# Mixture of experts on Trainium2: the second product in four 64x64 tiles of the array, and the bias products of a half put in one group

### What does this kernel compute?

```python
perm = (logits == jnp.max(logits, axis=-3, keepdims=True)).astype(x.dtype)
permuted = jnp.einsum('bntd,bntes->bnesd', grouped, perm)
inner = jax.nn.relu(jnp.einsum('bnesd,esdf->bnesf', permuted, W1) + b1)
result_permuted = jnp.einsum('bnesf,esdf->bnesd', inner, W2) + b2
result = jnp.einsum('bnesd,bntes->bntd', result_permuted, perm)
x = x + jnp.tanh(g_ffn[0]) * result
```

### What does the change do?

W2, the hidden values and the routing choices are laid out so that the experts of a group g (4 sets s of 32 rows each) share a column of `w2T`. Each product of the quarter now holds two experts, block-diagonal in a 64x64 tile. Four such tiles follow each other, and the two row tiles write different banks. A quarter thus has 64 products in place of 32, each of 64 rows, 64 columns of weights and 128 columns streamed. `hidden_wide` has two buffers, each half as large. In `sums` all 16 bias products of a half stand ahead of the wait for the transposes, and the 32 scatter products behind it. W2 is read in contiguous runs of 64 elements (256 B) where it was 128 (512 B), the choices of a block are loaded by 8 DMAs where it was one, b2 likewise. In the second part only the order of the experts changes, with the layout of the loads of W1 and b1.

```diff
-    w1_v = a["L0_ffn_W1"].rearrange("(r g) s (p t) f -> p r (g s) (t f)", r=4, t=DT)
+    w1_v = a["L0_ffn_W1"].rearrange("g s (p t) f -> p (g s) (t f)", t=DT)
...
-    w2_v = a["L0_ffn_W2"].rearrange("(r g) s (q y t) f -> r q y (g s) (t f)", r=4, q=4, t=YT)
+    w2_v = a["L0_ffn_W2"].rearrange("g s (q t y e) f -> s q t y g (e f)", q=4, t=2, e=2)
...
-        wide = sb("hidden_wide", [P, NJ, 4, GB])
+        wide = [sb(f"hidden_wide{n}", [P, NG, 2, GB]) for n in range(2)]
...
+        def in_order():
+
+            for c, e, i in itertools.product(range(CB), range(2), range(2)):
+                first = S * KG * c + 2 * i + e
+                yield 64 * c + 32 * e + KG * i, slice(first, first + S * (KG - 1) + 1, S)
...
                 def load_choices(k):
-                    sp.dma_start(choices[:, :], scratch["choices"][:, bass.ds(k * TB, TB)]).then_inc(choices_in, 16)
+                    for to, es_rows in in_order():
+                        sp.dma_start(choices[to:to + KG, :], scratch["choices"][es_rows, bass.ds(k * TB, TB)]).then_inc(choices_in, 16)
...
-                    for half in range(2):
-                        js = slice(half * NJ // 2, (half + 1) * NJ // 2)
-                        dve.wait_ge(w2_in[2 * q + half], 64)
-                        dve.transpose(w2T[:, js, q * QW:(q + 1) * QW].rearrange("p j (y t) -> p j t y", t=YT),
-                                      w2_raw[:, q, js, :, :]).then_inc(w2_turned, 1)
+                    for t in range(2):
+                        dve.wait_ge(w2_in[2 * q + t], 64)
+                        for e in range(2):
+                            at = q * QW + t * QP + e
+                            ins = dve.transpose(w2T[:, :, at:at + QP - 1:2], w2_raw[:, q, t, :, e, :])
+                        ins.then_inc(w2_turned, 1)
...
-                        for i in range(JG):
-                            j = g * JG + i
-                            mm = pe.matmul(ps[:, g % RING, i * QW:(i + 1) * QW], wide[:, j, :, :].rearrange("p r n -> p (r n)"),
-                                           w2T[:, j, q * QW:(q + 1) * QW], start=True, stop=True)
-                        mm.then_inc(down, 1)
+                        for x in range(KB):
+                            for c in range(CB):
+                                g = KG * c + KB * (n // 2) + x
+                                for i in range(2):
+                                    at = slice(64 * i, 64 * i + 64)
+                                    mm = pe.matmul(ps[64 * c:64 * c + 64, (n + i) % RING, x * QW:(x + 1) * QW],
+                                                   wide[par][at, g, :, :].rearrange("p e n -> p (e n)"),
+                                                   w2T[at, g, q * QW:(q + 1) * QW], start=True, stop=True)
+                                    if x == KB - 1 and c == CB - 1:
+                                        mm.then_inc(down, 1)
...
-                    pe.wait_ge(turned, ev(k, 4, 2 * h + 1))
...
-                            acc = sum_bank(i)[:, o, :]
-                            t = 2 * i + o
-                            who = permR[:, t * P:(t + 1) * P]
-                            pe.matmul(acc, who, b2H[:, at], start=True, stop=False)
-                            pe.matmul(acc, who, b2L[:, at], start=False, stop=False)
+                            who = permR[:, (2 * i + o) * P:(2 * i + o + 1) * P]
+                            pe.matmul(sum_bank(i)[:, o, :], who, b2H[:, at], start=(o == 0), stop=False)
+                            pe.matmul(sum_bank(i)[:, o, :], who, b2L[:, at], start=False, stop=False)
+                    pe.wait_ge(turned, ev(k, 4, 2 * h + 1))
+                    for i in range(PAIRS):
+                        for o in range(2):
                             for g in range(P // G):
-                                mm = pe.matmul(acc[g * G:(g + 1) * G, :], who[:, g * G:(g + 1) * G].bitcast(F32),
-                                               answers[:, h, :, t * (P // G) + g, :], start=False, stop=True)
+                                t = 2 * i + o
+                                n = t * (P // G) + g
+                                mm = pe.matmul(sum_bank(i)[g * G:(g + 1) * G, o, :], permR[:, n * G:(n + 1) * G].bitcast(F32),
+                                               answers[:, h, :, n, :], start=False, stop=(o == 1))
                         mm.then_inc(summed, 1)
```

More of the change, by code:

```diff
@@ L3 @@
 from contextlib import ExitStack
+import itertools
 import numpy as np
@@ L898, in experts_up @@
         chosen = [sb(f"chosen{n}", [P, EB, N]) for n in range(2)]
-        w1 = [sb(f"w1_{n}", [P, 4, JB, DT, F]) for n in range(2)]
+        w1 = [sb(f"w1_{n}", [P, EB, DT, F]) for n in range(2)]
         hidden = [sb(f"hidden{n}", [P, JB, N]) for n in range(2)]
@@ L941, in load_w1 @@
                 def load_w1(k, par):
-                    for r in range(4):
-                        sp.dma_start(w1[par][:, r, :, :, :].rearrange("p j t f -> p j (t f)"),
-                                     w1_v[:, r, bass.ds(k * JB, JB), :]).then_inc(w1_in[par], 16)
+                    for j in range(JB):
+                        sp.dma_start(w1[par][:, 4 * j:4 * j + 4, :, :].rearrange("p e t f -> p e (t f)"),
+                                     w1_v[:, bass.ds(k * EB + 4 * j, 4), :]).then_inc(w1_in[par], 16)
                 for f in range(FILLS):
@@ L952, in _ @@
                 with nc.allow_non_contiguous_dma(reason="b1 as columns"):
-                    b1_v = a["L0_ffn_b1"].rearrange("(r g) s f -> r f (g s)", r=4)
-                    for r in range(4):
-                        sp.dma_start(b1[r * F:(r + 1) * F, :], b1_v[r]).then_inc(b1_in, 16)
+                    b1_v = a["L0_ffn_b1"].rearrange("g s f -> s f g")
+                    for s in range(4):
+                        sp.dma_start(b1[s * F:(s + 1) * F, :], b1_v[s]).then_inc(b1_in, 16)
                 sp.dma_start(scratch["choices"], permT_all[:, :]).then_inc(choices_out, 16)
@@ L1039, in _ @@
                     dve.wait_ge(perm_turned, t + 1)
-                    src = ps[:, 4 + t % 4, 0:P // 2].bitcast(F16).rearrange("p (r k j) -> p r k j", r=4, j=JB)
-                    dst = perm[:, t, :].rearrange("p (k r j) -> p r k j", r=4, j=JB)
-                    dve.tensor_copy(dst, src).then_inc(perm_copied, 1)
+                    dve.tensor_copy(perm[:, t, :], ps[:, 4 + t % 4, 0:P // 2].bitcast(F16)).then_inc(perm_copied, 1)
                 def one(k, par):
@@ L1094, in up @@
                     for j in range(JB):
-                        for r in range(4):
-                            mm = pe.matmul(ps[r * F:(r + 1) * F, 4 + j, 0:N], w1[par][:, r, j, t, :], chosen[t % 2][:, r * JB + j, :],
+                        for s in range(4):
+                            mm = pe.matmul(ps[s * F:(s + 1) * F, 4 + j, 0:N], w1[par][:, 4 * j + s, t, :], chosen[t % 2][:, 4 * j + s, :],
                                            start=(t == 0), stop=(t == DT - 1))
@@ L1112, in experts_down @@
 def experts_down(nc, sh, a, scratch, out):
-    ES, F, N, DT, C, G = sh.ES, sh.F, sh.N, sh.DT, sh.C, sh.G
-    NJ = ES // 4
+    ES, F, N, C, G, S = sh.ES, sh.F, sh.N, sh.C, sh.G, sh.S
+    NG = ES // S
+    CB = 2
+    KG = NG // CB
+    KB = 4
     GB = 32
@@ L1124, in experts_down @@
     TB = GB * G
-    JG = 4
     QW = C // 4
     HW = C // 2
-    YT = QW // 32
-    FQ = NJ // JG
+    QP, HP = QW // 2, HW // 2
+    FQ = ES // 4 // KB
     RING = 4
@@ L1136, in experts_down @@
     hid_v = scratch["hidden"].rearrange("j p n -> p j n")
+    b2_v = a["L0_ffn_b2"].rearrange("g s d -> (g s) d")
     with ExitStack() as es:
@@ L1143, in sem @@
             return es.enter_context(nc.semaphore(name))
[L1145 to L1150, removed]
-        wide = sb("hidden_wide", [P, NJ, 4, GB])
+        w2T = sb("w2T", [P, NG, C])
+        answers = sb("answers", [P, 2, HP, GB, 2])
+        w2_raw = answers[:, :, :, :, :].rearrange("p h d n e -> p (h d n e)").rearrange("p (q t g e f) -> p q t g e f", q=4, t=2, g=NG, e=2)
+        stage = sb("stage", [P, 2, QP, 32, 2])
+        hid = sb("hid", [P, NG, GB])
+        wide = [sb(f"hidden_wide{n}", [P, NG, 2, GB]) for n in range(2)]
+        quarters, pieces = sb("pieces32", [P, 4]), sb("pieces64", [P, 2])
         choices = sb("choices", [P, TB], F16)
@@ L1157, in experts_down @@
         b2 = x2[:, PAIRS - 1, :, :].rearrange("p a d -> p (a d)")
-        pieces = sb("pieces32", [P, 4])
         g_raw, gate = sb("g2_raw", [P, 1]), sb("gate2", [P, 1])
@@ L1163, in experts_down @@
         g_in, b2_in = sem("g_in"), sem("b2_in")
-        masks, gate_done = sem("masks32_made"), sem("gate2_done")
+        gate_done = sem("gate2_done")
         w2_turned = sem("w2_turned")
@@ L1167, in experts_down @@
         hid_in, choices_in = sem("hid_in"), sem("choices_in")
-        wide_made = sem("wide_hidden_made")
+        masks, wide_made = sem("masks32_made"), sem("wide_hidden_made")
```

(99 more changed lines are left out.)

### Where does the old version spend its time?

The page is one execution under the profiler, slowest core; times in us unless marked ns, Lnnn a source line. Parts: engine busy times, 40 slices in busy tenths (PEclk is TensorE's granted clock), DMA queues, the critical chain, the costliest instruction groups (busy, mean ns, idle before and its releaser), DMA issues. The chain is left out here.

```text
span 1935.4 us, 42752 instructions
## 1 busy us (share of the span) xinstructions
PE 1838.4 (95%) x16576; PEld 1621.6 (84%) x16576; DVE 1169.0 (60%) x2088; ACT 742.9 (38%) x1459; POOL 507.5 (26%) x545
## 2 busy tenths in 40 slices
PE   8999999999999999999999999997499958999998
PEld 6899999899999999899999999996387847777776
DVE  4666676666676666666666666654144448445554
ACT  2343443344343443434343443432144423444443
POOL 0233232422333232432324222331133111111110
PEclk9999999999999999999999999997799989999999
DMA  5122322222222322223222222212942267333333
GB/s 190 52 71 87 105 88 70 75 94 103 76 70 82 105 92 70 70 91 104 84 70 79 97 103 70 70 39 74 282 126 66 66 132 155 104 104 103 103 103 120
DMA packets 173460, 185.98 MB, mean 96 GB/s; under 512 B 42656, under 2 KB 137376, under 8 KB 169248
## 3 DMA queue, kind: packets, MB, share of 16 engines
q1 hardware_dynamic: 173376, 184.74, 31.7%
HBM read 135.16 MB, written 49.55 MB: 95 GB/s over the span
## 5 line engine op out<-in xcount | busy, mean ns | idle before, releaser
L479 POOL TENSOR_TENSOR ctxL<-ctx_raw,ctxH 125x512 fp32r<-125x512 f32 x192 | 253.5, 1354 | 36.7 <-ACT ctxH L567 36.7
L1386 PE MATMUL ps_down<-w2T,hidden_wide 128*128 128x128 f32 x1792 | 210.5, 281 | 29.1 <-DVE w2T L1322 22.9
L1386 PEld LDWEIGHTS ps_down<-w2T,hidden_wide 128*128 128x128 f32 x1792 | 207.3, 197 | 36.8 <-DVE w2T L1322 23.9
L727 PE MATMUL ps<-probsTL,ctxH 125*128 125x224 f32 x768 | 216.4, 282 | 0.0
L495 ACT ACTIVATE probs<-ps,exp_shift 128x750 f32<-128x750 f32 x64 | 56.7, 887 | 403.8 <-DVE exp_shift L600 403.8
L729 PE MATMUL ps<-probsTH,ctxH 125*128 125x224 f32 x768 | 210.8, 275 | 0.0
L728 PE MATMUL ps<-probsTH,ctxL 125*128 125x224 f32 x768 | 210.2, 274 | 0.0
L1304 ACT ACTIVATE stage<-ps_down 128x512 f32<-128x512 f32 x224 | 138.5, 625 | 179.8 <-PE ps_down L1386 168.9
L472 POOL TENSOR_TENSOR x<-x,out_bias_row 128x512 f32<-128x512 f32 x64 | 81.1, 1290 | 452.7 <-DMA x<-in_x 444.7
L1341 DVE STREAM_TRANSPOSE answers<-stage 128x4096 f32<-128x4096 f32 x28 | 126.6, 4527 | 85.9 <-ACT stage L1304 85.8
L727 PE MATMUL ps<-ctxTL,atH 128*96 128x376 f32 (+1 forms) x512 | 172.6, 337 | 0.9 <-DVE x L637 0.9
(11 more groups left out here) (140 smaller groups left out, 4151.1 us busy)
## 6 DMA issues: line engine op xcount, KB each, us to landing
ctx_raw<-in_ctx SPq DMA_DIRECT2D x32, 1500.0 KB
x_pairs<-x_scratch SPq DMA_DIRECT2D x56, 256.0 KB, 3.4
out<-x_pairs SPq DMA_DIRECT2D x56, 256.0 KB, 2.5
tok<-halves_scratch SPq DMA_DIRECT2D x3, 3584.0 KB, 29.3
xn<-in_x SPq DMA_DIRECT2D x32, 256.0 KB, 3.1
x<-in_x SPq DMA_DIRECT2D x32, 256.0 KB, 4.4
x_scratch<-x SPq DMA_DIRECT2D x32, 256.0 KB, 2.0
halves_scratch<-token_halves SPq DMA_DIRECT2D x32, 256.0 KB, 2.9
```

The source lines that it names most:

```text
L479: pool.tensor_tensor(ctxL[:, c, :], ctx_raw[1 - par][:, c, :], ctxH[:, c, :].bitcast(F32), ALU.subtract).then_inc(ctx_low, 1)
L727: pe.matmul(out, lh, rl, start=first, stop=False)
L1386: mm = pe.matmul(ps[:, g % RING, i * QW:(i + 1) * QW], wide[:, j, :, :].rearrange("p r n -> p (r n)"), w2T[:, j, q * QW:(q + 1) * QW], sta ...
```

### How long did it take before?

| what | before |
|---|---|
| the profiled execution's own time | 1937.12 us |
| its span | 1935.4 us |
| TensorE (PE) busy | 1838.4 us, 95% |
| VectorE (DVE) busy | 1169.0 us, 60% |
| ScalarE (ACT) busy | 742.9 us, 38% |
| GpSimd (POOL) busy | 507.5 us, 26% |
| L1386, second product, PE busy | 210.5 us, 1792 records |
| L1409, scatter, PE busy | 86.4 us, 896 records |
| L1406 and L1407, bias, PE busy | 43.0 and 31.4 us, 112 records each |
| L1322, transposes of W2, DVE | 8 of 3.9 us, the first at 1578.3 us |

### What was predicted before the run?

TensorE sets the pace at 46.7 us a block before; afterwards VectorE does, at 33 us at best, taken as 37. 1934 - 63 (blocks) + 14 (W2) = 1885 us, 8 times in 10 between 1856 and 1915.

### Did it help?

| | before | after |
|---|---|---|
| median | 1934.04 us (4 runs, 1931.75 to 1936.71) | 1876.49 us (4 runs, 1869.18 to 1879.77) |
| the profiled execution's own time | 1937.12 us | 1877.22 us |
| its span | 1935.4 us | 1875.4 us |

What follows compares the result with a forecast made beforehand.

Steps and rivals of the forecast that it cites:

- The tiles halve a quarter's products: TensorE, second product: four 64x64 tiles at once take a quarter from 7.15 to about 3.6 us.
- The sums shrink: TensorE, sums of each half: scatter and grouped bias products together take 6 us where it was 9.05.
- The grouped bias products: TensorE, sums of a half: 16 grouped bias products take about 2 us.
- The scatter: TensorE, sums of a half: 32 products of 256 columns take about 3.9 us, from 16 of 224 in 1.72.
- VectorE takes over at 33 us a block: Steady blocks: transposes 18.1, adds 6.1 and waits for x2 8.7 us make 33 us a block at best.
- a lower clock and slower loads of x2 make it 37: Steady blocks: TensorE's clock drops behind idle time before the scatter; with slower x2 loads, 2 to 4 us a block.
- W2 in runs of 256 B costs 14 us more, exposed: Loading of W2: 40 us in 512 B runs, 14 us more in 256 B runs, with VectorE and TensorE waiting.
- The factor of 1.35: Loading of W2: 256 B runs take 1.35 times the 40 us of 512 B runs.
- 63 us saved in the blocks: Steady blocks: 9.7 us saved a block in about 6.5 blocks, 63 us.
- The forecast's way to a slower kernel: Tiles don't overlap, clock mostly lower, 47 us a block again, W2 costs 20 us: 1955 us; slower given 0.06.

### Why was the prediction right, and where a step of it was not?

The kernel went from 1934.0 to 1876.5 us. The main cause is that TensorE, never idle in the steady blocks before, got less to do in two places. With the bias products grouped and nothing else changed the kernel took 1907.7 us, 25 us off; with the 64x64 tiles and the layout that they need, but the sums in their old order, it took 1899.1 us, 34 us off; the sum of 59 is the measured 57.5 within 2 us. The prediction was 1885 us, with 1856 to 1915 as its range. Below, a quarter is the second product for 128 of the 512 output columns, and a half is two quarters with their sums (16 bias and 32 scatter products); a block of 32 groups is two halves.

**The tiles halve a quarter's products, from 7.15 to about 3.6 us.** The direction was right, the size a little off: 64 products (128 records) took 1.98 + 2.13 = 4.1 us of work, 32 ns a record. But TensorE fills its four PSUM banks in 2.1 us and then waits until ScalarE, which also needs 2.1 us for four, has emptied two of them, so two quarters lasted 9.9 us, not 8.2. Of 28 x 3.0 = 85 us of TensorE's work 34 came off the time. The Trainium skill's page "TensorEngine Tiling (Array Packing)", section "PSUM Bottleneck", says that tiling speeds up TensorE and not the emptying of PSUM, which may then become the limit. By that rule the trace agrees: from 1640 to 1850 us TensorE waited 34 times for ScalarE, 16.2 us, where it waited for nothing before.

**The sums shrink from 9.05 to about 6 us a half.** They took 6.8 us where nothing interrupts them. The grouped bias products took 2.1 us, as forecast (2). The scatter was mis-sized: 4.7 us and not 3.9. The forecast took its rate from the first product's tiled matmuls, 54 ns a record of 224 columns; the scatter's 64 records of 256 columns took 74 ns each. The difference in columns explains 61 of them; the streamed operand of the scatter is strided, which was not tested as the cause. What grouping removes is the alternation between products over the whole array and in tiles: a tile of 128 tokens took 1.13 us in the alternating order and 6.8 / 8 = 0.85 in groups. The same page of the Trainium skill, section "Key Properties", says that changing the tiling mode drains TensorE. By that rule the trace agrees: the weight load of the first bias product behind a scatter stood idle for 0.54 us before the change, one in every tile, and did not begin ahead of its product. No run separates the change of tiling from the rest of the order, so that it is the cause is argued and not shown; the 25 us of the new order are measured.

**VectorE takes over at 33 us a block, a lower clock and slower loads of x2 make it 37.** The mean was 36.5 us (2 x 18.3), so the number held, in part by luck. VectorE's waits for x2, the loaded values to which it adds each half's sums, did grow, from 61.1 to 69.4 us, or 1.2 us a block. The lower clock came behind a wait for the transposes, as the forecast had it, only once in ten halves: TensorE waited 3.4 us, the granted clock was 0.50, and the scatter took 5.8 us in place of 4.8. Twice it came behind idle time that the forecast did not have, with no cause shown in the profile: 3.0 us (clock 0.56), and 5.6 us where TensorE's loop over two blocks goes back (0.52). By the durations of the products behind the three, the clock cost about 4 us in five blocks, an estimate; the unforeseen idle time itself is 8.6 us of these five blocks. With TensorE's blocks written out in place of the loop, the kernel took 1866.7 us in place of 1876.5, and a block 34.5 us (17.3 a half), with VectorE at work or waiting for x2 nearly all the time. So VectorE does set the undisturbed half. It is not alone, though: with x2 loaded six pairs ahead in place of two, VectorE waited 66 us for ScalarE and the halves grew no shorter (18.6 us against 18.3), as TensorE bound to ScalarE needs 16.4 to 17.1 us.

**W2 in runs of 256 B costs 14 us more, exposed.** This is the step that failed. The factor of 1.35 behind the 14 us rested on no measured row. The last 24 of W2's 32 loads, by the time that their issue took, came at 199 GB/s where it was 213, 2.0 us more, and the first eight took 1.3 us more. A larger delay was not in the forecast: 8.4 us of issues of the choices and b2 stood between W2's loads where it was 1.3, and with one load for the choices in place of eight the first add began 4.3 us earlier. Even so VectorE's first add began at 1633.3 us against 1633.4. Two things hid the delay. VectorE's transposes of W2 took 19.0 us in place of 31.2, and the last quarter's alone won back 3.3 us. And the third part started 2.7 us earlier than before (W2's first load at 1568.4 us against 1571.2). All kernels with the new layout have this, 1567.5 to 1569.4, and the one with only the sums grouped does not, 1571.4; what in the layout does it was not isolated.

**The sum.** Forecast: 63 us saved in the blocks and 14 lost at the start. Measured in the profiled runs: 60.0 us saved from the first add to the last, and 0.1 at the start. So the forecast is too high by W2's 14 us and too low by 3 us in the blocks, 11 us in the profiled runs; by the medians, whose difference is 57.5 us and not 60, it is 9. The forecast's way to a slower kernel, a clock at its lower level through much of each block, did not come: in windows of 50 us from 1640 to 1840 us the granted clock was 0.93 to 1.00.

### What carries over to other kernels?

Matmuls in different tiling of the array that alternate can cost more than their columns: compare the time from one start to the next in the alternating order with that of the same products in a row, and try grouping them; here that gave 25 us with no change of data or layout. When TensorE gets faster behind a ring of PSUM banks, work out the next two limits and not one: here VectorE's chain (17.3 us a half) and TensorE bound to ScalarE (16.4 to 17.1) were so close that removing the first one's waits left the halves no shorter. A loop whose engine never waited may hide what going back costs; once that engine runs dry, look for idle time without a cause at the place where the loop goes back. A smaller run in a load's layout is to be priced with the number of loads that the layout needs: here the extra issues delayed W2 by 7 us and the shorter runs by about 3.

### What did the runs show of the hardware that was not expected?

- Going back in TensorE's loop over two blocks (some 2,700 records with the weight loads) left it idle for 5.6 us, and for 4.9 to 6.0 us in three more kernels with the same loop, one of them with the sums in their old order; with the blocks written out, it was gone. Before the change, with one block in the loop, TensorE had no idle time there at all. Which of the two, the longer loop or the faster consumption, makes the gap was not separated.
- W2's last 6.3 MB, by the time that their issue took, came at 199 GB/s in runs of 256 B and at 213 in runs of 512 B; in the best stretches of 6 us it was 210 and 212. The share of the DMA engines' time rose from 1.22 to 1.36 there. The Trainium skill's page "DMA: Bandwidth & Descriptors", section "Specifications", puts the smallest transfer for full rate at 512 B. By that rule the trace agrees, with a loss of 7% over this load and of 1% in its best stretches.
- VectorE's transposes of W2 took 1.23 us for 1024 elements a partition (two are 2.4 us) where one of 2048 took 3.9. The number of elements is the same in all. What changed is the arrangement written, from steps of four elements to steps of two, and the one read, from elements in a row to 32 out of every 64. Which of them is the cause was not tested.
- A quarter in four 64x64 tiles took 4.1 us for 16 rounds of four products, 0.26 us a round. A float32 product over the whole array with the same 128 columns streamed took 14.3 / 64 = 0.22 us.
